# Linear attention in an adaLN and expert block: sums kept transposed and dense, denominators from a scan of the keys

### What does this kernel compute?

```python
qkv = jnp.einsum('bld,ed->ble', x, w_qkv)
q, k, v = (_phi(qkv[0]), _phi(qkv[1]), qkv[2])      # phi(x) = elu(x) + 1, per head
def step(carry, inp):
    S, z = carry
    q_t, k_t, v_t = inp
    S = S + k_t[..., :, None] * v_t[..., None, :]
    z = z + k_t
    num = jnp.einsum('bhde,bhd->bhe', S, q_t)
    den = jnp.maximum(jnp.sum(z * q_t, axis=-1, keepdims=True), EPS)
    return ((S, z), num / den)
...
return jnp.einsum('bld,ed->ble', out, w_out)
```

### What does the change do?

The values lose the column of ones. They are stored 32 columns a head with the upper 16 zero, and every second head reads a window that starts 16 columns earlier, so that two heads share 32 rows of OB and the transposed sums of all 16 heads fill two 128 x 128 blocks. The state becomes two dense block-diagonal matrices (Sd). The denominators of a group of four tiles are computed ahead: VectorE scans the keys along the tokens (key_sums), GpSimd multiplies the running sums with the queries, TensorE sums over each head's rows (key_dots), VectorE clamps and inverts (denominators), GpSimd spreads the reciprocals to 16 columns a head (rx), and TensorE transposes them beside the keys (key_rows). VectorE multiplies OB with these columns straight from PSUM (normalise_heads), and the output product takes that in plain float32. The keys are projected before the queries. The two transposes of before, the copy of OB by ScalarE and the split of the normalised sums go away. The diff, cut to its core:

```diff
+                if q == 3 and group_ok(gn + 1):
+
+                    N = G + 1
+                    pool.wait_ge(phi_done, 4 * N + 4)
+                    pool.wait_ge(zc_done, N + 1)
+                    for cc in range(DC):
+                        pool.tensor_tensor(CK[:, cc, :], CK[:, cc, :], QT[:, 1 - gp, cc, :], ALU.mult).then_inc(wq_done, 1)
...
+                if q == 3 and group_ok(gn + 1):
+
+                    N = G + 1
+                    if not tile_ok(n - 1):
+                        pool.wait_ge(rden_done, N + 1)
+                    pool.tensor_copy(rx[:], rden[:].rearrange("p t h -> p (t h)").unsqueeze(2).to_broadcast(
+                        [P, GT * H, DH])).then_inc(rx_done, 1)
...
-                if tile_ok(n - 1):
-                    act.wait_ge(av_done, T)
-                    at_least(act, on_full, T - 1)
-                    act.activation(OTs[:].rearrange("p a i -> p (a i)"), OB[:], ACT.Copy).then_inc(ot_done, 1)
...
                     act.wait_ge(knt_full, T + 1)
                     at_least(act, state_full, T - 1)
-                    act.activation(Kn[:, tp, :], MA[:, 0:D], ACT.Copy).then_inc(kn_done, 1)
+                    at_least(act, an_done, T - 1)
+                    act.activation(KR[:, tp].rearrange("p k d -> p (k d)"), MA[:], ACT.Copy).then_inc(kn_done, 1)
...
-                if tile_ok(n - 1):
-                    act.wait_ge(at_full, T)
-                    at_least(act, op_full, T - 1)
-                    act.activation(ATs[:, 0].rearrange("p c i -> p (c i)"), MA[:, 0:D], ACT.Copy).then_inc(at_hi, 1)
...
-            def normalise_heads(T, between):
-
-                on = MD[:].rearrange("p (h w) -> p h w", h=H)
-                dve.wait_ge(on_full, T)
-                dve.tensor_scalar(den[:].unsqueeze(2), on[:, :, DH:DH + 1], DEN_EPS, None, ALU.max).then_inc(den_done, 1)
-                between(False)
-                dve.wait_ge(den_done, T)
+            def normalise_heads(T, tp):
+
+                dve.wait_ge(av_done, T)
+                dve.wait_ge(kn_done, T)
+                at_least(dve, op_full, T - 2)
+                dve.tensor_tensor(An[:, 1 - tp].rearrange("p c i -> p (c i)"), OB[:, 0:D], KR[:, 1 - tp, 1, :],
+                                  ALU.mult).then_inc(an_done, 1)
+
+            def key_sums(G, gn, cc, npar):
+
+                N = G + 1
+                dve.wait_ge(phi_done, 4 * N + cc + 1)
+                if gn + 1 >= 1:
+                    dve.wait_ge(den_full, N)
+                k = KT[:, npar, cc, :]
+                dve.tensor_tensor_scan(CK[:, cc, :], k, k, zc[:, cc:cc + 1] if gn + 1 >= 1 else 0.0, ALU.add,
+                                       ALU.max).then_inc(ck_done, 1)
+
+            def key_carry(it, G, npar):
+
+                N = G + 1
+                keep_it = carry[:].rearrange("p a b -> p (a b)")[:, bass.ds(it, 1)] if npar == 1 else 1.0
+                dve.wait_ge(ck_done, 2 * N + 2)
+                dve.tensor_scalar(zc[:].unsqueeze(2), CK[:, :, GW - 1:GW], keep_it, None, ALU.mult).then_inc(zc_done, 1)
+
+            def denominators(G, gn, T, n):
+
+                N = G + 1
+                dve.wait_ge(den_full, N + 1)
+                if tile_ok(n - 1):
+                    dve.wait_ge(op_full, T)
+                dve.tensor_scalar(den[:], den_ps, DEN_EPS, None, ALU.max).then_inc(den_done, 1)
+                dve.wait_ge(den_done, N + 1)
+                if gn + 1 >= 1:
+                    dve.wait_ge(rx_done, N)
                 dve.reciprocal(rden[:], den[:]).then_inc(rden_done, 1)
-                between()
-                dve.wait_ge(rden_done, T)
-                at_least(dve, at_full, T - 1)
-                dve.tensor_tensor(An[:], on[:, :, 0:DH], rden[:].unsqueeze(2).to_broadcast([P, H, DH]),
-                                  ALU.mult).then_inc(an_done, 1)
-
-            def attention_lo(T):
-
-                dve.wait_ge(at_hi, T)
-                dve.tensor_tensor(ATs[:, 1].rearrange("p c i -> p (c i)"), MA[:, 0:D],
-                                  ATs[:, 0].rearrange("p c i -> p (c i)").bitcast(F32),
-                                  ALU.subtract).then_inc(at_lo, 1)
 
             def state(it, T, j):
 
                 keep_it = carry[:].rearrange("p a b -> p (a b)")[:, bass.ds(it, 1)] if j == 7 else 1.0
                 dve.wait_ge(state_full, T + 1)
-                dve.scalar_tensor_tensor(Sbd[:, :, 0:SW], SB[:, 0:H * SW].rearrange("p (h w) -> p h w", h=H),
-                                         keep_it, headmask[:], ALU.mult, ALU.mult).then_inc(sbd_done, 1)
-
-            def phi(G, m, npar):
+                dve.scalar_tensor_tensor(Sd[:].rearrange("p c n -> p (c n)"), SB[:, 0:D], keep_it,
+                                         headmask[:].rearrange("p c n -> p (c n)"), ALU.mult,
+                                         ALU.mult).then_inc(sbd_done, 1)
+
...
+                if tile_ok(n - 1):
+                    normalise_heads(T, tp)
                 if tile_ok(n):
                     masked_scores(T, 0, tp, n)
...
-                if tile_ok(n - 1):
-                    normalise_heads(T, between)
+                if q == 2 and stage1:
+                    key_sums(G, gn, 0, npar)
...
                     state(it, T, j)
                 between()
+                if q == 3 and stage1:
+                    denominators(G, gn, T, n)
                 if tile_ok(n - 1):
                     b = halves(it, 0 if j >= 1 else 1)
...
-            def head_rows(T, q):
-
-                pe.wait_ge(ot_done, T)
-                at_least(pe, og_done, T - 1)
-                for i in range(4):
-                    last = pe.transpose(MD[:, i * P:(i + 1) * P], OTs[:, i, :], ident[:])
-                last.then_inc(on_full, 1)
-
-            def key_rows(T, q, gp):
-                at_least(pe, at_lo, T - 1)
+            def key_rows(T, G, q, gp):
+                if q == 0:
+                    pe.wait_ge(rx_done, G + 1)
+                at_least(pe, kn_done, T)
                 for cc in range(DC):
-                    last = pe.transpose(MA[:, cc * P:(cc + 1) * P], KT[:, gp, cc, q * P:(q + 1) * P], ident[:])
+                    pe.transpose(MA[:, cc * P:(cc + 1) * P], KT[:, gp, cc, q * P:(q + 1) * P], ident[:])
+                for cc in range(DC):
+                    last = pe.transpose(MA[:, D + cc * P:D + (cc + 1) * P],
+                                        rx[:, q * H + cc * HC:q * H + (cc + 1) * HC, :].rearrange("p h e -> p (h e)"),
+                                        ident[:])
                 last.then_inc(knt_full, 1)
 
             def from_state(T, q, gp):
 
-                at_least(pe, ot_done, T)
+                at_least(pe, an_done, T)
                 at_least(pe, sbd_done, T)
-                for i in range(4):
-                    mm(OB[:, i * P:(i + 1) * P], Sbd[:, 4 * i:4 * i + 4, :].rearrange("p h w -> p (h w)"),
-                       QT[:, gp, i // 2, q * P:(q + 1) * P], start=(i == 0), stop=False, skip_group_check=True)
+                for cc in range(DC):
+                    mm(OB[:, cc * P:(cc + 1) * P], Sd[:, cc, :], QT[:, gp, cc, q * P:(q + 1) * P], start=(cc == 0),
+                       stop=False, skip_group_check=True)
 
             def from_tile(T, q, gp, tp, part):
 
                 pe.wait_ge(sm_done, 4 * T + 2 + 2 * part)
-                for i in (part, part + 2):
+                values = VA[:, gp, q].rearrange("p h w -> p (h w)")
+                for cc in range(DC):
                     for a in range(4):
-                        h = 4 * i + a
-                        last = mm(OB[32 * a:32 * a + SW, i * P:(i + 1) * P], VA[:, gp, q, h, :], Sm[:, tp, h, :],
-                                  start=False, stop=(part == 1), skip_group_check=True)
+                        at = (HC * cc + 2 * a + part) * VW - DH * part
+                        last = mm(OB[32 * a:32 * a + 32, cc * P:(cc + 1) * P], values[:, at:at + VW],
+                                  Sm[:, tp, HC * cc + 4 * part + a, :], start=False, stop=(part == 1),
+                                  skip_group_check=True)
                 if part == 1:
                     last.then_inc(av_done, 1)
 
             def add_to_state(T, q, gp, tp, j):
                 pe.wait_ge(kn_done, T + 1)
-                both = SB[:, 0:H * SW]
                 if j == 0:
 
-                    mm(both.rearrange("p (h w) -> p h w", h=H), ident[:], Sbd[:, :, 0:SW], start=True, stop=False,
+                    mm(SB[:, 0:D], ident[:], Sd[:].rearrange("p c n -> p (c n)"), start=True, stop=False,
                        skip_group_check=True)
                 for cc in range(DC):
-                    last = mm(SB[:, cc * HC * SW:(cc + 1) * HC * SW].rearrange("p (h w) -> p h w", h=HC),
-                              Kn[:, tp, cc * P:(cc + 1) * P], VA[:, gp, q, cc * HC:(cc + 1) * HC, 0:SW],
+                    last = mm(SB[:, cc * P:(cc + 1) * P].rearrange("p (h w) -> p h w", h=HC),
```

(173 more changed lines are left out.)

### Where does the old version spend its time?

The page is one execution under the profiler, slowest core; times in us unless marked ns, Lnnn a source line. Parts: engine busy times, 40 slices in busy tenths (PEclk is TensorE's granted clock), DMA queues, the critical chain, the costliest instruction groups (busy, mean ns, idle before and its releaser), DMA issues.

```text
span 1079.6 us, 24171 instructions
## 1 busy us (share of the span) xinstructions
PE 961.9 (89%) x8392; PEld 781.0 (72%) x8392; DVE 648.7 (60%) x2021; ACT 524.7 (49%) x1082; POOL 511.5 (47%) x633
## 2 busy tenths in 40 slices
PE   4999998898998989899898989983089999999994
PEld 2777776676766767676676766762079999999994
DVE  5666776575665657566665675656235665666652
ACT  3655564463534536445453544422055555555552
POOL 3124255435554454454534654355615555555554
PEclk9999999998989889898898989987579999999997
DMA  9960000101001010110101001000035455545543
GB/s 332 375 195 21 21 32 31 63 2 62 31 31 61 1 61 5 57 44 9 46 1 45 29 8 34 2 28 25 20 92 99 81 97 103 99 79 97 90 71 39
DMA packets 58076, 70.67 MB, mean 65 GB/s; under 512 B 6059, under 2 KB 53562, under 8 KB 57736
## 3 DMA queue, kind: packets, MB, share of 16 engines
q0 software_dynamic: 17664, 21.66, 11.4%
q1 hardware_dynamic: 29080, 33.70, 10.2%
q10 hardware_dynamic: 11248, 14.30, 3.8%
HBM read 28.45 MB, written 47.85 MB: 71 GB/s over the span
## 4 chain that ended last, share of the span: by engine, by line
PE 84%; issue 6%; DVE 3%; another core or an unknown queue 2%; POOL 2%; DMA 1%; ACT 1%; DVEq 0%; ACTq 0%; POOLq 0%; SPq 0%
PE SC L1206 13%; PE SC L1449 12%; PE PJ L1298 8%; PE OB L1239 8%; PE OB L1230 6%; PE MA L1464 5%; PE MD L1464 5%; PE MD L1272 5%; PE PJ L1308 4%; PE MD L1216 4%; PE SB L1252 3%; PE MA L1265 2%; PE PJ L1424 2%; PE MA L1222 1%
## 5 line engine op out<-in xcount | busy, mean ns | idle before, releaser
L863 DVE TENSOR_TENSOR Sm<-SC,tri 128x512 f32<-128x512 f32 x256 | 166.7, 684 | 116.9 <-PE SC L1206 92.3
L498 POOL TENSOR_TENSOR X<-X,og 128x256 f32 (+1 forms) x64 | 46.8, 732 | 235.5 <-DVE og L1066 235.0
L1206 PE MATMUL SC<-QM,KT 32*128 32x256 f32 x1024 | 156.5, 423 | 1.9 <-issue 1.9
L482 POOL DMA_INDIRECT slot_rows<-Hrow,sloti x128 | 127.7, 998 | 45.1 <-issue 38.9
L540 POOL DMA_INDIRECT out<-QT,desti x80 | 125.0, 1563 | 33.5 <-issue 33.5
L1206 PEld LDWEIGHTS SC<-QM,KT 32*128 32x128 f32 x1024 | 93.0, 195 | 40.7 <-issue 28.4
L1239 PE MATMUL OB<-Sm,VA 128*17 128x128 f32 x2048 | 97.9, 283 | 23.3 <-issue 23.1
L1298 PE MATMUL PJ<-hT,w_qkv 128*128 128x512 f32 x384 | 111.4, 430 | 5.1 <-POOL hT L492 5.1
L611 ACT ACTIVATE EX<-PJ 128x512 f32<-128x512 f32 x64 | 38.3, 598 | 145.1 <-PE PJ L1298 82.8
L492 POOL TENSOR_TENSOR hT<-N,hT 128x512 fp32r<-128x512 f32 x32 | 40.7, 1293 | 106.5 <-ACT hT L598 106.5
L1239 PEld LDWEIGHTS OB<-Sm,VA 128*17 128x17 f32 x2048 | 51.8, 98 | 51.3 <-issue 44.5
(11 more groups left out here) (209 smaller groups left out, 2082.5 us busy)
## 6 DMA issues: line engine op xcount, KB each, us to landing
slot_rows<-erow ACTq DMA_DIRECT2D x1, 10880.0 KB, 52.0
Hrow<-slot_rows SPq DMA_DIRECT2D x32, 272.0 KB
X<-x SPq DMA_DIRECT2D x16, 512.0 KB, 5.3
out<-X SPq DMA_DIRECT2D x16, 512.0 KB
QT<-slot_rows SPq DMA_DIRECT2D x8, 272.0 KB
slot_rows<-Hrow,sloti POOLq DMA_INDIRECT x128
N<-wd SPq DMA_DIRECT2D x4, 512.0 KB, 4.3
h2T<-wd SPq DMA_DIRECT2D x4, 512.0 KB, 4.9
```

Source lines behind the costliest of these rows:

```text
L482: pool.indirect_dma_start(xe, bass.IndirectOffsetOnAxis(sloti[:, k, t:t + 1], 0), Hrow[:, 1 - gp, t, :], None, bounds_check=SLOTS - 1, oob ...
L498: pool.tensor_tensor(xt, xt, og[:], ALU.add).then_inc(x1_done, 1)
L863: dve.tensor_tensor(o, SC[r % 2][:].rearrange("p (c s i) -> p c s i", c=2, s=2), tri[:].unsqueeze(1).unsqueeze(1).to_broadcast([P, 2, 2, P ...
L1206: last[k] = mm(SC[k][:, cc * 2 * P:(cc + 1) * 2 * P], KT[rows, gp, cc, q * P:(q + 1) * P], QM[rows, tp, :, cc, :], start=True, stop=True)
```

### What were the times without the change?

| | before |
|---|---|
| median of three runs | 1079.7 us (1078.21 to 1081.81) |
| the profiled execution | 1081.34 us, its span 1079.6 us |
| TensorE matmuls busy | 961.9 us, 89% of the span |
| VectorE busy | 648.7 us, 60% |
| ScalarE busy | 524.7 us, 49% |
| GpSimd busy | 511.5 us, 47% |
| chain that ended last | TensorE 84%, issue 6%, VectorE 3% |
| from 60 to 730 us | span 670 us, TensorE busy 626.96 us, VectorE 432.60 us, granted clock 0.93 |

### What did the forecast say?

The prediction took TensorE to bound the attention stage (84% of the chain that ended last). 1079.7 us less 55 won on TensorE plus 45 of new waits gave about 1070 us, range 1035 to 1105.

### Did it help?

Change in run time: +3.5%.

The kernel became slower: 1114.25 us, median of ten runs (1112.48 to 1118.35), against 1078.45 us for the kernel before in the same comparison (1069.75 to 1081.81). The ratio is 1.0346, with a 95% interval of 1.0318 to 1.0375. The span of the profiled execution is 1112.8 us (before 1079.6).

What follows compares the result with a forecast made beforehand.

Steps and rivals of the forecast that it cites:

- this wait: Next state product waits until VectorE, in order behind its end-of-tile work, empties the bank: about 1.3 us, 2 after second tile.
- TensorE wins 55 us: On TensorE: net about 45 us less work plus 10 us of idle time gained before the removed rows.
- the waits cost 45 us: TensorE's waits for VectorE before state products: some 45 us once stretches of low TensorE clock are taken off.
- 3.8 us in each of 16 groups: Upper size of TensorE's new waits per group, including half a microsecond for the reciprocals through GpSimd.
- The half microsecond for the reciprocals through GpSimd: Part of the new wait per group: half a microsecond for reciprocals going through GpSimd, within up to 3.8 us.
- 45 us of busy time: TensorE's net work: 113 us leaves, against new reciprocal transposes, column-sum passes and a dearer output product.
- 10 us of idle time: TensorE idle time before the removed rows (6.3 + 2.7 + 11.5 us), of which 10 us counted as gained.
- half of its time, 39: State products on TensorE: half of their 77.3 us, 39 us, was to leave.
- The output product's 10 us: Output product on TensorE: four plain passes in place of six split ones, perhaps 10 us dearer.
- the column sums' 20 to 39 us: Added on TensorE: sixteen passes with eight result columns per group, 0.15 us or less each, 20 to 39 us.
- it ends slower if the waits come in full and the clock falls after them, at 1100 us: Whole kernel: full TensorE waits for VectorE, then a lower granted clock, give about 1100 us; chance of slower 0.38.

### Why was the prediction wrong?

The main cause of the measured outcome is a wait of 74.0 us in all that the change put on TensorE: the next tile's state product may not start until VectorE has multiplied the last tile's sums out of the one bank, and VectorE comes to that behind the gate, statistics and feature map of the tile before. With that multiply moved ahead of the statistics and the feature map, and nothing else changed, the kernel took 1066.06 us in place of 1114.25; with ScalarE emptying the bank 1065.5 us; and the old kernel, with VectorE copying the bank at that place, 1142.71 us in place of 1079.87. So without that wait the loss is gone, and VectorE at that place makes a loss without the rest of the change.

The prediction had named this wait and put it at 45 us. The step of it that failed is the other one, that TensorE wins 55 us: with most of the wait taken away the change wins 14.

- **That this wait would arise, and how long it is.** Right. The prediction named it from the tail of VectorE's work on a tile and read 1.3 us after the first tile of a group (the times it read from give 1.4) and 2 us after the second; the trace after has 1.16 to 1.42 us after the first tile in 13 of 16 groups and, after the second tile of an early group, 2.01.
- **That the waits cost 45 us.** Near in size, but not for the reason given, so the agreement is partly luck. From 3.8 us in each of 16 groups (61 us) the prediction took a quarter off, on the ground that in stretches of low clock TensorE would be the later engine anyway. The trace shows the contrary: the waits sum to 74.0 us, and the long ones stand at such stretches. After the second tile eight of the 16 groups wait 2.5 to 2.8 us, and their state products then take 1.22 or 1.23 us, against 0.71 us behind most of the shorter waits. After the third tile, where the prediction counted nothing, the wait is 0.4 to 0.6 us; after the fourth it is 1.3 to 1.8 us in four groups, and most groups have none. The half microsecond for the reciprocals through GpSimd did not come: their transposes have no idle time before them. But not all of the 74.0 us is lost by VectorE's order. With only the multiply moved, TensorE's busy time is the same (937.2 us against 937.5) and the span is 46.1 us shorter, 1066.7 us: 18.1 us of that wait stay, and some idle time moves to the scores.
- **That 55 us are won on TensorE.** Wrong, and the step that failed: 45 us of busy time and 10 us of idle time were counted. In the run with only the multiply moved, which has all of the rest of the change, the kernel took 1066.06 us against 1079.87 before: 13.8 us won. Were the 18.1 us of wait that are left in it gone too, it would be an estimated 32, and still not 55.
  - The busy time of TensorE fell by 24.7 us, not 45. In the kernel after, the state product fell by 25.6 us and not by half of its time, 39: in an undisturbed tile four passes show 0.61 us, or 0.71 behind a wait, and the eight of before 1.06. The projections took 11.3 us more, which was not foreseen. The output product's 10 us and the column sums' 20 to 39 us were sized well (10.1 and 29.6 us).
  - The idle time of TensorE did not fall by 10 us but rose by 11.8, from 117.7 to 129.5. The 20.5 us before the removed and replaced rows did go, but 18.1 us stand before the state product, and the idle time before the scores rose from 1.9 to 21.6 us, while that before the product of masked scores and values fell from 23.3 to 11.1. Idle time that left one row came back at others. Eight of the ten waits that make up the 18.1 us stand before state products of 1.22 or 1.23 us, and the kernel before too has moments in which VectorE and ScalarE stand and the trace names no releaser in the core; what ends these stays open.
- **That it ends slower if the waits come in full and the clock falls after them, at 1100 us.** This was named as the other side, and its first half happened. The second did not: the mean granted clock was 0.924 before and 0.917 after, and with most of the wait gone it was 0.930 (ScalarE empties the bank) and 0.916 (the multiply moved), in runs whose medians are 0.6 us apart. Stretches of half clock there are, as this timeline of TensorE after shows (start us, duration; a tile after a short wait, then one after a long wait):

```profile
317.79 0.71 PE L1255 MATMUL OB<-QT,Sd 128*128 128x128 f32 x4 [1.42 <-DVE An L875]
318.26 1.65 PE L1324 MATMUL PJ<-hT,w_qkv 128*128 128x512 f32 x6
...
332.50 1.23 PE L1255 MATMUL OB<-QT,Sd 128*128 128x128 f32 x4 [2.77 <-DVE An L875]
333.38 2.91 PE L1324 MATMUL PJ<-hT,w_qkv 128*128 128x512 f32 x6
```

After 2.77 us of waiting, behind a stretch in which VectorE stood for 4.49 us up to 328.35 with no releaser named, the state product takes 1.23 in place of 0.71 us and the projection 2.91 in place of 1.65, at a granted clock of 0.66 from 330 to 340 us: part of the stretch ran at the lower of the two levels, 1.2 GHz. But the kernel before has such stretches too, on its scores (2.08 us at 305.60 against 1.13), and with most of the wait taken away the projections stayed at 119.5 to 121.8 us. So the half clock moved to other rows, and it is not what made the loss: the run with only the multiply moved has the same mean clock and no loss.

Together, in spans of the profiled executions: -12.9 in place of -55 and +46.1 in place of +45 lead from 1079.6 to 1112.8 us in place of 1070. That the change ends slower and not a little faster is the wait; that the forecast missed it is the gain.

### What carries over to other kernels?

When a buffer passes from one engine to another, ask not how long the new engine takes to empty it but what stands before that in its order: here a multiply of 0.41 us a tile kept TensorE waiting for 74.0 us in all, and moving it ahead of the work before it made the kernel 48 us faster. Price the gain as strictly as the loss: idle time before a row that is removed can come back before another row, as it did here, and a group with half the passes can take more than half the time (0.61 us against 1.06). And the sum of the waits at a row is not yet their price; the run that takes only the wait away gives it (46 us of span, where 74.0 us of waits stood).

### What did the runs show of the hardware?

The scan of the keys and the masking of the scores on VectorE, both over 128 x 512 float32 (busy us, mean ns, idle before):

```profile
L866 DVE TENSOR_TENSOR Sm<-SC,tri 128x512 f32<-128x512 f32 x256 | 166.3, 682 | 128.4 <-PE SC L1233 123.6 <-issue 4.8
L885 DVE TENSOR_TENSOR_SCAN CK<-KT,zc 128x512 f32<-128x512 f32 x30 | 38.2, 1275 | 0.0
```

The scan takes 1275 ns, 1.87 times the multiply of 682 ns, which reads one operand from PSUM. The Trainium skill, DVE: opcode table, instruction layouts, handler registers and perf-mode slots, section "Datapath and trigger behaviour", says that the built-in scan runs at half throughput; the trace agrees about so far.

A column sum with 8 result columns costs TensorE not much less than a pass with 128: 29.6 us / 256 = 0.12 us, against 77.3 us / 512 = 0.15 us for the state product of before. And the plain float32 output product has a mean of 394 ns a pass, against 291 ns in split float32, and its busy time over the 64 tiles is 69.5 us against 59.4: four passes cost more than six.
